# Row maxima of the second attention layer turned alone and put into the queries by DMA, first keys taken from SBUF, finer steps: a two-layer gated cross-attention block

**Trace summary.** How to read it: one execution, slowest core, us unless ns; L and a number is a source line. 1 busy time by engine, 2 the same in 40 slices (tenths; PEclk the granted TensorE clock), 3 DMA queues, 4 the chain that set the end, 5 groups by cost and what they waited for, 6 DMA issues and landing times.

```text
span 686.6 us, 11049 instructions
## 1 busy us (share of the span) xinstructions
PE 595.2 (87%) x3664; PEld 467.9 (68%) x3664; DVE 470.5 (69%) x1153; ACT 444.2 (65%) x827; POOL 246.0 (36%) x511
## 2 busy tenths in 40 slices
PE   0441798889999999999999999999999999999886
PEld 0221476667787877777777878777777777777665
DVE  4431667676877778686868688786868686867453
ACT  2311646758676767667676867676776768678851
POOL 4302334443433425152434343351525242431220
PEclk9985889999999999999999999999999999999999
DMA  8342404000000000000000000000000000000000
GB/s 271 110 70 61 187 16 102 16 9 14 14 15 14 9 17 17 16 17 15 16 17 16 14 15 17 14 8 17 17 7 11 7 11 7 10 7 7 3 8 16
DMA packets 24135, 21.19 MB, mean 31 GB/s; under 512 B 9888, under 2 KB 23120, under 8 KB 23120
## 3 DMA queue, kind: packets, MB, share of 16 engines
q1 hardware_dynamic: 21632, 13.27, 7.6%
q0 software_dynamic: 1888, 4.87, 2.4%
q10 hardware_dynamic: 560, 2.36, 1.0%
HBM read 12.80 MB, written 5.24 MB: 26 GB/s over the span
## 4 chain that ended last, share of the span: by engine, by line
PE 69%; ACT 10%; SPq 6%; DVE 5%; issue 5%; DMA 3%; POOL 1%; DVEq 0%
PE bank L647 14%; PE bank L650 13%; PE bank L655 12%; PE bank L689 7%; PE bank L649 7%; PE bank L730 7%; PE bank L721 4%; SPq L311 3%; ACT pt L564 2%; DVE work L1001 2%; PE bank L718 2%; PE bank L801 1%; PE bank L719 1%; ACT work L589 1%; ACT qt L557 1%
## 5 line engine op out<-in xcount | busy, mean ns | idle before, releaser
L564 ACT ACTIVATE pt<-bank 128x512 f32<-128x512 f32 x192 | 107.7, 607 | 18.4 <-PE bank L721 14.6
L957 DVE TENSOR_REDUCE q<-bank 128x4 f32<-128x512 f32 x128 | 85.2, 687 | 20.6 <-PE bank L689 18.3
L647 PE MATMUL bank<-w_r,at_hi 128*128 128x352 f32 x256 | 88.5, 346 | 7.5 <-DVE ht_lo L1089 6.3
L612 ACT ACTIVATE ht_hi<-bank 128x512 fp32r<-128x512 f32 (+1 forms) x96 | 51.2, 550 | 59.5 <-PE bank L655 59.5
L650 PE MATMUL bank<-w_r,at_lo 128*128 128x352 f32 x256 | 82.6, 324 | 0.0
L1001 DVE SCALAR_TENSOR_TENSOR work<-bank,cw,work 128x176 f32<-128x176 f32 x128 | 45.4, 396 | 48.7 <-PE bank L650 24.0
L435 POOL TENSOR_SCALAR lose<-lose 128x256 bf16<-128x256 bf16 x32 | 15.0, 469 | 162.4 <-DVE lose L1017 161.3
L1089 DVE TENSOR_TENSOR ht_lo<-bank,ht_hi 128x512 fp32r<-128x512 f32 (+1 forms) x96 | 57.5, 613 | 10.4 <-ACT ht_hi L612 9.8
L957 DVE TENSOR_REDUCE q0b<-bank 128x4 f32<-128x512 f32 x64 | 42.5, 687 | 28.1 <-PE bank L689 28.1
L647 PEld LDWEIGHTS bank<-w_r,at_hi 128*128 128x128 f32 x256 | 48.4, 189 | 17.1 <-issue 12.4
L655 PE MATMUL bank<-ident,work 128*128 128x128 f32 x336 | 51.2, 278 | 6.3 <-DVE work L1001 3.0
(11 more groups left out here) (159 smaller groups left out, 1607.9 us busy)
## 6 DMA issues: line engine op xcount, KB each, us to landing
w_r<-in_w POOLq DMA_DIRECT2D x1, 3168.0 KB, 12.2
x<-in_x SPq DMA_DIRECT2D x16, 128.0 KB, 2.1
work<-in_w_up ACTq DMA_DIRECT2D x2, 1024.0 KB, 7.1
k<-kd SPq DMA_DIRECT2D x128, 12.0 KB
out<-y SPq DMA_DIRECT2D x16, 128.0 KB, 1.7
w_r<-in_w POOLq DMA_DIRECT2D x1, 1536.0 KB, 6.9
kd0a<-down_hi SPq DMA_DIRECT2D x8, 128.0 KB, 5.8
k0a<-kd0a SPq DMA_DIRECT2D x64, 16.0 KB, 1.7
```

The costliest lines, as they stand in the source:

```text
L564: act.activation(pt[:, g, :], PV[g % 2][:, :], ACT.Exp, scale=float(HD[L]) ** -0.5)\
L612: act.activation(ht_hi[:, 4 * t:4 * t + cols // P, :], DOWN[b][:, 0:cols].rearrange("p (k t) -> p k t", t=P), ACT.Copy)\
L647: pe.matmul(o, a_hi, w_hi, start=first, stop=False, skip_group_check=free)
L957: dve.tensor_reduce(o, QK[(1 + m) % 2][:, :].rearrange("p (g t) -> p g t", t=T), AX.X, ALU.max, negate=True).then_inc(S["a_r"], step)
```

**Timings so far.**

| what | value |
|---|---|
| median of 3 runs | 687.39 us (686.73 to 689.52) |
| the profiled execution | 688.91 us, span 686.6 us |
| mean granted TensorE clock | 0.973 |
| TensorE (PE) busy | 595.2 us, 87% |
| VectorE (DVE) busy | 470.5 us, 69% |
| ScalarE (ACT) busy | 444.2 us, 65% |
| GpSimd (POOL) busy | 246.0 us, 36% |

**Reference program.**

```python
x = x + tanh(g_xattn[0]) * L0_xattn(layernorm(x), ctx, ctx, Wc, bc)   # 16 heads, 4 groups, softmax, then Wc
x = x + tanh(g_ffn[0])   * L0_ffn(layernorm(x), w_gate, w_up, w_down) # SwiGLU, hidden 1024, best 2 of each 4 kept
x = x + tanh(g_xattn[1]) * L1_xattn(layernorm(x), ctx, ctx)           # 32 heads, 8 groups, softmax
x = x + tanh(g_ffn[1])   * L1_ffn(layernorm(x), ...)                  # 8 experts of 176, top 2, and a shared one
```

**Modification.** For layer 1 the reductions write their maxima to a tile `mx` of their own. One transpose of it (32 rows) goes to PV, ScalarE copies 32 by 128 values to `mt`, and two DMAs on SyncE's queue put the rows into the spare rows of `qt`. The second transposes, their two copies and the memset are gone. At the start the context's first 256 columns are loaded and split first, and the keys of samples 0 and 1 are copied from SBUF; the keys go to DRAM in 6 DMAs in place of 33, after x of sample 2 has been asked for. Constants of layer 1 and the weights' preparations are put at later places. The third part cuts the steps finer and has a new table of numbers for all engines.

```diff
-                        o = q1[:, j, 4 * t:4 * t + 4, 3 * HD1:3 * HD1 + 1].rearrange("p g o -> p (g o)")
+                        o = mx[:, t, :, j]
...
-                    turn(PV[0], lambda j: q1[:, j, 0:4].rearrange("p g b -> p (g b)"), HPG).then_inc(S["a_mt_ps"], 1)
-                    turn(PV[1], lambda j: q1[:, j, 4:8].rearrange("p g b -> p (g b)"), HPG).then_inc(S["a_mt_ps2"], 1)
+                    pe.transpose(PV[0][0:2 * 4 * HPG, 0:P], mx[:, :, :, :].rearrange("p t g j -> p (t g j)"), ident[:, :])\
+                      .then_inc(S["a_mt_ps"], 1)
...
-                    if g == 0:
+                    if g == 0 and L == 0:
                         wait(pe, "a_mt", n)
-                        if L == 1:
-                            wait(pe, "a_mt2", i)
+                    elif g == 0:
+                        pe.wait_ge(ld_m[c], 32 * use(i))
...
-                    act.activation(qt[b][:, 0, :], PV[0][:, :], ACT.Copy).then_inc(S["a_mt"], 1)
-                    wait(act, "a_mt_ps2", i)
-                    act.activation(qt[b][:, 1, :], PV[1][:, :], ACT.Copy).then_inc(S["a_mt2"], 1)
+                    act.activation(mt[:, :], PV[0][0:2 * 4 * HPG, 0:P], ACT.Copy).then_inc(S["a_mt"], 1)
...
-                if L == 1:
-
-                    wait(pool, "a_mt_ps2", i)
-                    pool.memset(q1[:, :, :, 3 * HD1:3 * HD1 + 1], 0.0).then_inc(S["a_mclear"], 1)
...
+            def maxima(L, i):
+                if L == 1:
+                    wait(sp, "a_mt", at[L, i])
+                    b = at[L, i] % 2
+                    for t in range(2):
+                        rows = slice(HPG * 4 * t, HPG * 4 * (t + 1))
+                        sp.dma_start(qt[b][3 * HD1:P:BLK, t, :].bitcast(F32), mt[rows, :].bitcast(F32))\
+                            .then_inc(ld_m[i % 2], 16)
...
-                for h, step in ((0, norm_read), (1, keys_read), (3, result)):
+                for h, step in ((0, norm_read), (1, keys_read), (0, maxima), (3, result)):
                     if 0 <= t - h < len(units):
                         step(*units[t - h])
+                if t == 0:
+                    stage_keys()
+                if t == 2:
+                    first_keys_1()
```

```diff
+            def first_k0(i, s, hi, lo):
+                cols = slice(T * i, T * (i + 1))
+                for g in range(G0):
+                    rows = slice(HD0 * g, HD0 * (g + 1))
+                    for r in (BLK * g, BLK * g + HD0):
+                        sp.dma_start(k0a[s][r:r + HD0, g, :].bitcast(F32), hi[rows, cols]).then_inc(ld_k0[s], 16)
+                    if lo is not None:
+                        sp.dma_start(k0b[s][BLK * g:BLK * g + HD0, g, :].bitcast(F32), lo[rows, cols])\
+                            .then_inc(ld_k0[s], 16)
...
+            first_k0(0, 0, kh.bitcast(F32), None)
+            load_x(1, 1)
+            load_ct(0, 0)
+            load_ct(1, 1)
+            sp.wait_ge(S["c_kl"], 1)
+            sp.wait_ge(S["c_oh"], 2)
+            first_k0(1, 1, kh.bitcast(F32), kl.bitcast(F32))
...
+            def stage_keys():
+                sp.wait_ge(S["c_kh"], 2)
                 for a in range(2):
-                    sp.dma_start(kd0a[g, a], kh[HD0 * g:HD0 * (g + 1), :].bitcast(F32)).then_inc(S["scratch_k0"], 16)
...
+                    sp.dma_start(kd0a[:, a], kh.bitcast(F32)).then_inc(S["scratch_k0"], 16)
+                sp.wait_ge(S["c_kl"], 2)
+                sp.dma_start(kd0b.rearrange("g d n -> (g d) n"), kl.bitcast(F32)).then_inc(S["scratch_k0"], 16)
+                sp.dma_start(down_raw, w_down.rearrange("(k p) n -> p k n", p=P)).then_inc(S["ld_down"], 16)
+                for a, part in enumerate((kh, kh, kl)):
+                    sp.dma_start(kd1[:, a], part.bitcast(F32)).then_inc(S["scratch_k1"], 16)
+                sp.wait_ge(S["scratch_k0"], 16 * 3)
...
+            def split_keys():
+                dve.wait_ge(S["c_kh"], 2)
+                dve.tensor_tensor(kl[:, HEAD:], kt_raw[:, HEAD:], kh[:, HEAD:].bitcast(F32), ALU.subtract)\
+                   .then_inc(S["c_kl"], 1)
```

Of the finer steps, one of many, and one line of the table (each further number is one more step):

```diff
                 for k in range(KT):
+                    if k:
+                        yield
                     w = w13_r[:, k, 2 * PAIR * q + off:2 * PAIR * q + off + PAIR]
...
-                (2, 0): [41412, 45537, 45917, 47405, 50712, 56077],
+                (2, 0): [40913, 43206, 43207, 44676, 46174, 50799, 51022, 52507, 52737, 53443],
```

More of the change, by code:

```diff
@@ L168, in flamingo_block @@
         ld_ct = [sem(f"ld_ct{b}") for b in range(2)]
+        ld_m = [sem(f"ld_m{b}") for b in range(2)]
         ld_cl = [sem(f"ld_cl{b}") for b in range(2)]
@@ L246, in merge @@
                     steps += [(SLOT * n + t, n, h, run) for t in TIMES[name][h, L]]
-            steps += [(t, -1, 0, run) for t, run in weights]
+            steps += [(TIMES[name][part.__name__][0], -1, 0, part()) for part in once]
             for *_, run in sorted(steps, key=lambda s: s[:3]):
@@ L303, in _ @@
[L303 to L320, removed]
+            sp.dma_start(kt_raw[:, 0:HEAD], ctx_t[:, 0:HEAD]).then_inc(S["ld_kt"], 16)
+            load_x(0, 0)
+            sp.dma_start(graw[:, 0:2], g_x.partition_broadcast(P)).then_inc(S["ld_small"], 16)
+            sp.dma_start(graw[:, 2:4], g_f.partition_broadcast(P)).then_inc(S["ld_small"], 16)
@@ L322, in norm_read, with first_keys_1 @@
+            def first_keys_1():
+                for s in range(2):
+                    load_cl(s, s)
+                sp.wait_ge(S["c_k1"], 2)
+                sp.wait_ge(S["scratch_k1"], 16 * 3)
+                for s in range(2):
+                    load_k1(s, s)
             def norm_read(L, i):
@@ L353, in _ @@
         def _(pool):
[L355 to L360, removed]
             pool.memset(ident[:, :], 0.0).then_inc(S["c_mem"], 1)
+            pool.memset(pt[:, 0, :], 0.0).then_inc(S["c_mem"], 1)
@@ L362, in _, with one_hot_rows @@
+            pool.memset(q0a[:, :, :, :], 0.0).then_inc(S["c_mem"], 1)
             pool.memset(neg_half[:, :], -0.5).then_inc(S["c_mem"], 1)
-            pool.memset(half[:, :], 0.5).then_inc(S["c_mem"], 1)
-            pool.memset(tie[:, :, :, :], 0.0).then_inc(S["c_mem"], 1)
-            pool.wait_ge(S["c_mem"], 13)
+            pool.wait_ge(S["c_mem"], 2)
             pool.affine_select(out=ident[:, :], in_=ident[:, :], compare_op=ALU.not_equal, fill=1.0,
                                base=0, pattern=[[-1, P]], channel_multiplier=1).then_inc(S["c_sel"], 1)
-            for half_, row in ((0, HD0), (2, 3 * HD1)):
+            def one_hot_rows(half_, row):
@@ L374, in _ @@
+            for t in k0a:
+                pool.memset(t[:, :, :].bitcast(F32), 0.0).then_inc(S["c_mem"], 1)
+            pool.memset(q0b[:, :, :, :], 0.0).then_inc(S["c_mem"], 1)
+            for t in v0:
+                pool.memset(t[:, :, :], 0.0).then_inc(S["c_mem"], 1)
+            pool.wait_ge(S["c_mem"], 9)
             for t in v0:
                 pool.memset(t[:, :, HD0:HD0 + 1], 1.0).then_inc(S["c_sel"], 1)
-            for t in v1:
-                for r in range(2):
-                    pool.memset(t[:, 4 * r:4 * r + 4, ROW * r + HD1:ROW * r + HD1 + 1], 1.0).then_inc(S["c_sel"], 1)
@@ L520, in round_down @@
             def round_down():
-                act.wait_ge(S["scratch_k1"], 16 * 3 * G1)
+                act.wait_ge(S["scratch_k1"], 16 * 3)
+                for s in range(2):
+                    act.wait_ge(ld_k0[s], 16 * 3 * G0)
                 act.wait_ge(S["ld_down"], 16)
@@ L840, in ffn_2 @@
                             yield
-                            down(range(0, 4), down_hi, down_lo, 0, I0 // P - 1)
+                            down(range(0, 2), down_hi, down_lo, 0, I0 // P - 1)
+                            yield
+                            down(range(2, 4), down_hi, down_lo, 0, I0 // P - 1)
                             yield
@@ L858, in ffn_2 @@
                             wait(pe, f"f_sgx{q - 1}", i)
-                        gate_or_up(DOWN[0], b, q, 0, "f_g")
+                        if q == 2:
+                            wait(pe, "f_h0", n)
+                        yield from gate_or_up(DOWN[0], b, q, 0, "f_g")
                         yield
@@ L887, in _ @@
         def _(dve):
+            dve.wait_ge(S["c_sel"], 2)
+            for s in range(2):
+                dve.tensor_copy(k0b[s][:, :, :], pt[:, 0, :].rearrange("p (g t) -> p g t", g=4)).then_inc(S["c_oh"], 1)
             dve.wait_ge(S["c_kh"], 1)
-            dve.tensor_tensor(kl, kt_raw, kh.bitcast(F32), ALU.subtract).then_inc(S["c_kl"], 1)
-            for s in range(2):
-                dve.memset(k0a[s][:, :, :].bitcast(F32), 0.0).then_inc(S["c_oh"], 1)
-            dve.wait_ge(S["c_sel"], 3)
@@ L893, in _ @@
-            for s in range(2):
-                one_hot = [pt[:, h, :].rearrange("p (g t) -> p g t", g=4) for h in (0, 2)]
-                dve.tensor_copy(k0b[s][:, :, :], one_hot[0]).then_inc(S["c_oh"], 1)
-                for t in range(2):
```

(8 more changed lines are left out.)

256 lines of the change are left out of this document (181 added, 75 removed), and 30 rows, old and new, of the table TIMES.

**After the run.** The kernel now needs 5.0% less time.

The changed kernel takes 653.04 us (652.9 to 653.92, 4 runs) beside 687.32: a ratio of 0.9498 with an interval of 0.9476 to 0.9521. The profiled execution has a span of 651.4 us, 35.2 less than before. 653 had been forecast, so the sum was right. Its terms were not: two misses, of 11 and 12 us, stand against each other, and that they cancel is luck.

A forecast was written before the change was run, and what follows sets the result against it. TensorE's own work was taken to bound the kernel, with waits at the start; -21.5 (start), -1.9 (query), -8.4 (twelve pairs) and -2.4 (last four units) sum to -34.2, from 688.9 to 654.7, 653 for the median; range 637 to 670.

The forecast's parts named there:

- The start: Staging and x of sample 2: unit 2's first q·k at 47 instead of 68.48, -21.5 us (bounds -6.5 and -30).
- the wide side: Staging at the start: pieces move at 225 GB/s like the 64-row piece, unit 2 at about 38, gain 30 us.
- The narrow rival: Staging: four and eight outer rows keep most DMA engines idle, unit 2 at 55 to 62, 661 to 668; chance .15.
- The 3.6 us: Staging by the skill's rule on outermost dimension: 22.3 us in place of 18.7, so 3.6 us less gain.
- the narrow end: Staging: kd1 and kd0a at 72 GB/s, kd0a ending at 31, unit 2 at about 62, a gain of 6.5 us.
- GpSimd's query: TensorE's 3.73 us wait at 85.61: query and VectorE's split no longer side by side, -1.9 us (bounds 0 and -3.7).
- The maxima: Each layer 1 pair: transposes removed save .8 us, one returning costs .2, the new DMA wait costs .6.
- The chain of 2.75 us: Maxima before a pair's first score: transpose, copy, issue, landing and hand-overs take 2.75 us, against 2.14 of cover.
- Finer steps: Each pair: about half of TensorE's idle 1.31 us goes, -.7 us.
- The last four units: End of layer 1: chain hidden behind 26 or more matmuls, .6 us saved each, -2.4 us (bounds 0 and -5).
- The slower one: SyncE's queue: maxima's DMAs wait behind eight key loads, 3.7 us more in each of 16 units, 712 us; chance .05.
- Finer steps pay in full: Pairs: each falls by 2.0 us, 24 in place of 8.4, so 637 us; chance .10.

The follow-up runs named there:

- keys_first: The changed kernel with w_down and the three kd1 writes moved behind sample 2's key loads and sample 3's x on SyncE's queue; 649.34 us, ratio 0.9453.
- the wide shape: The changed kernel with kd0a staged in eight writes of 16 rows and kd1 in three of 64 rows; 644.7 us, ratio 0.9371.
- score_later: The changed kernel with the first two scores of layer 1 a few steps later in TensorE's order; 652.29 us, ratio 0.9456.

**Why the prediction was right in sum and wrong in its terms.**

*The start (-21.5 forecast; -12.4 measured, together with GpSimd's term).* The order of events was right: x is no longer late, the low keys' split on VectorE holds the staging, and the keys behind the staging set unit 2. The step that failed is the choice of the rate. I stayed "on the wide side" because the new pieces have 64 rows of source; the engines' share followed the outermost dimension, .29 for kd0a's four rows and .25 where its writes stand alone (keys_first). The narrow rival (unit 2 at 55 to 62, chance .15) is what happened, 58.06, and the wide shape gave 49.19, as the term had been meant. The rule of the Trainium skill that the prediction weighed (page "DMA: Bandwidth & Descriptors", section "Why a DMA increments its semaphore by 16 and not by 1") was the better guide: the trace agrees, with four engines of sixteen in the .25. The 3.6 us that I worked out from it were too few. They slowed the staging alone, while unit 2's keys were then also loaded beside the rest of kd1, 13.2 us from the landing of kd0a and kd0b to the first q·k where keys_first took 5.8. Two readings were off as well. The 401 GB/s were not the rate of 16-row pieces: of the .80 MB in that window .50 went over another queue than SyncE's, with the up weights. And kd0a, which the narrow end had from about 16.5 on, was asked for at 24.70, in part since x of sample 2 ahead of it waits 4.9 us for GpSimd to have copied v of sample 0.

*GpSimd's query (-1.9).* From unit 2's first q·k to unit 4's it was 40.1 us before (68.48 to 108.61) and is 38.3 after (58.06 to 96.40), 1.8 less, and the wait of 3.73 us at unit 3 is gone. So the size came out; as other waits have come in that stretch (1.57 us on an exponential, 2.31 on a norm), it isn't shown that this wait alone made it.

*The maxima (0 in a pair by .8 - .2 - .6; .2 measured).* The chain of 2.75 us was 2.93. The transpose was over-priced (.04 for .2), and the cover under-priced: 2.68 us of other rows in front of the score where I had 2.14, of it .26 lost between two expert matmuls (360.47 to 360.89, where the step is .16 else). So the wait on the DMA was .25 and not .6. What the transposes free is mostly not gained: beside the pair without the maxima's new way TensorE's busy time falls by .33 (35.57 to 35.24), its idle time goes from .48 to .60, and the wait on the DMA stands where one on an exponential stood.

*Finer steps (-.7; -1.33 measured).* Here the largest term was mis-sized. I took half of the pair's idle 1.31 us, because one of the two waits is on VectorE, "which has as much to do as before". It has (28.44 us in a pair before, 28.39 after), but the wait was one of order, not of load: it went with the new order, and score_later, which moves two scores, brought a wait on the same low part back. Which of the many moved steps did it, no run separates. The new order gave 14.6 us in eleven pairs, where the half would have been 7.7.

*The last four units (-2.4; -6.3 measured).* Only the transposes were priced there. They were hidden as forecast (TensorE has no wait on the maxima's DMA there) and gave 1.4. Some 1.5 are the granted clock, and the remaining 3.4 came with the finer steps, which no step of the prediction had.

*The rivals.* The slower one did not come: the maxima's DMAs are issued at 360.47, right behind the copy, with the last key load at 358.39, so the queue was free, though the slack is 1.7 us and not the 5.5 of before. "Finer steps pay in full" came nearly true, and was hidden by the narrow staging: two rivals happened at once, and cancelled.

**What to carry to other kernels.**

Waits on one engine that follow each other closely should not be added up before it is known that they are separate: here removing work ahead of the first (on the maxima's DMA, 1.22 us) took away the second (on the low part, .42), and where the first was taken away by other means (score_later), the second came back (.96). Idle time that ends on a busy engine may still be a matter of order; before half of it is written off, ask how long the row waited for had been ready to start. And in this kernel a few big DMAs were only better than many small ones where the outermost dimension gave all DMA engines a share: the same 4 MB cost 9 us less at the first unit that waits for them with another shape alone.

**What the runs showed that was not expected.**

The copies of 8 KB from SBUF to SBUF at the very start took a median of 9.5 us to land, beside 1.6 for 8 KB loaded from DRAM later, and the first q·k was at 16.4 to 17.1 us in some runs and at 19.6 to 20.3 in others, whatever the edit. Two issues of kd1 held SyncE's queue for 11.74 us, where 24 smaller ones had taken 21 us in all; in keys_first, issued after kd0a and kd0b had landed, the same two took 1.24, so their shape alone does not hold the queue. And GpSimd's query, freed from one split, met another: 2.79 us before, 2.78 us at 40.87 beside the split of the up weights after, where TensorE waited only .29 for it.
